# One graph-attention kernel on eight cores: idle matmuls on a zeroed tile, y squares of six groups on ScalarE, contiguous blocks in HBM, a new order of the work

## What was changed

- A new tile `idle` is zeroed by VectorE. TensorE multiplies it by itself into the unused 254 columns of a PSUM bank of O (`keep_warm`, two matmuls each): 10 times before the first transposes, 6 times before the transposes of the queries, and 18 times more at beats of the table.
- The squares of y are summed by ScalarE for groups 2 to 7 and by VectorE for groups 0 and 1; before it was groups 4 to 6 on ScalarE.
- x, y, y transposed and adj are laid out on the host so that each group is one contiguous block; the sizes of the DMAs are the same.
- SyncE's loads take their order from a table. All groups of x now stand ahead of most of adj, and the first group of y transposed stands ahead of x.
- All other tables have new numbers. Code for three options that no table uses here (squares of x on ScalarE, float32 values with float16 keys, `low_keys`) is added.

```diff
-F32_GROUPS = 3
 F32_STEPS = (16, 17, 20, 31)
+F32_KEYS = (0, 1, 2)
+F32_VALUES = (0, 1, 2)
+WARM = 2
+WARM_FIRST = 10
+WARM_SECOND = 6
...
 TENSOR_AT = dict(
-    turn_keys=[None, 4, 4, 33, 46, 54, 69, 72],
-    turn_att=[107, 136],
-    project=[110, 143],
-    turn_q1=[124, 161],
-    products=[35, 44, 52, 59, 71, 76, 93, 93, 96, 96, 100, 117, 120, 120, 126, 131, 159, 163, 180, 184, 194,
-        200, 219, 231, 237, 240, 256, 257, 286, 286, 287, 287],
+    warm=[-68, -68, -56, -56, -56, 31, 94, 111, 125, 125, 125, 257, 260, 262, 262, 294, 294, 294],
+    turn_keys=[None, 4, 14, 29, 43, 47, 61, 68],
+    turn_att=[110, 137],
+    project=[111, 139],
+    turn_q1=[125, 164],
+    products=[40, 40, 51, 62, 68, 76, 81, 93, 99, 99, 103, 123, 123, 124, 125, 132, 153, 166, 178, 190, 194,
+        209, 212, 230, 230, 246, 249, 250, 250, 250, 250, 254],
...
+    split_yv=[121, 127, 151, 158, 204, 204, 222, 271],
-    square_y=[None, None, None, None, 142, 180, 198, None],
+    square_y=[None, None, 96, 122, 124, 139, 147, 179],
...
+    stats_x=[None, -70, -70, -64, -54, -47, -30, -19],
+    low_keys=[None, None, None, None, None, None, None, None],
-    sum_y=[58, 70, 81, 88, None, None, None, 204],
-    max_y=[111, 111, 120, 123, 132, 197, 197, 222],
+    sum_y=[63, 80, None, None, None, None, None, None],
+    max_y=[103, 103, 103, 120, 135, 142, 172, 172],
...
-    inv_y=[158, 174, 176, 228, 246, 261, 287, 287],
-    rstd_1=[212, 279],
-    len_1=[169, 231],
+    rstd_x=[-61, -51, -45, -39, -26, 32, 53, 91],
+    inv_x=[-70, -37, 0, 1, 96, 102, 102, 103],
+    inv_y=[124, 136, 145, 157, 263, 263, 263, 286],
+    rstd_1=[122, 216],
+    len_1=[107, 201],
+)
+
+DMA_AT = dict(
+    x=[None, 4, 4, 17, 33, 47, 47, 60],
+    adj=[59, 103, 160, 161, 168, 172, 179, 186],
+    w=[26],
+    y=[178, 178, 199, 248, 270, 287, 294, 296],
+    yT=[-63, 114, 180, 187, 207, 265, 284, 284],
...
-                sp.dma_start(rows[:, group(g), 0:D], x_keys[:, group(g), :]).then_inc(x_in[g], 16)
+                sp.dma_start(rows[:, group(g), 0:D], x_keys[g]).then_inc(x_in[g], 16)
 
             def load_adj(g):
-                sp.dma_start(adj[:, group(g), :], adjT[:, group(g), :]).then_inc(adj_in[g], 16)
-
-            sp.dma_start(x_res[:, 0:GT // 2, :], x_own[:, 0:GT // 2, :]).then_inc(x_in[0], 16)
-            load_x(1)
-            load_x(2)
-            load_adj(0)
-            load_x(3)
-            load_adj(1)
-            for g in range(4, NG):
-                load_x(g)
-                load_adj(g - 2)
-            sp.dma_start(w_T[:, :], WT).then_inc(w_in, 16)
-            for g in range(NG):
-                if g < NF:
+                sp.dma_start(adj[:, group(g), :], adjT[g]).then_inc(adj_in[g], 16)
+
+            def load_w():
+                sp.dma_start(w_T[:, :], WT).then_inc(w_in, 16)
+
+            def load_y(g):
+
+                if fp32_values(g):
                     sp.wait_ge(products_done, last_with[g] + 1)
                 else:
                     sp.wait_ge(*split_low(g))
                 sp.wait_ge(x_ss, g + 1)
-                sp.dma_start(rows[:, group(g), 0:D], y_keys[:, group(g), :]).then_inc(y_in[g], 16)
+                sp.dma_start(rows[:, group(g), 0:D], y_keys[g]).then_inc(y_in[g], 16)
+
+            def load_yT(g):
                 if g >= YSLOTS:
                     sp.wait_ge(yT_lo, g - YSLOTS + 1)
-                sp.dma_start(y_T[:, g % YSLOTS, :], yT[:, cols(g)]).then_inc(yT_in[g], 16)
-                if g < 2:
-                    load_adj(NG - 2 + g)
+                sp.dma_start(y_T[:, g % YSLOTS, :], yT[g]).then_inc(yT_in[g], 16)
+
+            sp.dma_start(x_res[:, 0:GT // 2, :], x_own[:, 0:GT // 2, :]).then_inc(x_in[0], 16)
+            for beat in BEATS:
+                for g in due(DMA_AT["x"], beat):
+                    load_x(g)
+                for g in due(DMA_AT["adj"], beat):
+                    load_adj(g)
+                for _ in due(DMA_AT["w"], beat):
+                    load_w()
+                for g in due(DMA_AT["y"], beat):
+                    load_y(g)
+                for g in due(DMA_AT["yT"], beat):
+                    load_yT(g)
...
+            issued = [-1]
...
+                issued.append(i)
+
+            def keep_warm(first=False):
+
+                if issued[-1] == NS - 1:
+                    return
+                h = int(last_of[0, 0] <= issued[-1] < last_of[0, 1])
+                if issued[-1] >= last_of[0, 1]:
+                    pe.wait_ge(att_ready, 1)
+                for n in range(WARM):
+                    nc.tensor.matmul(O[:, h, FREE:512], idle[:, 0:P], idle[:, 0:512 - FREE], start=first and n == 0,
+                                     stop=True, skip_group_check=True)
+
+            pe.wait_ge(idle_ready, 1)
+            for n in range(WARM_FIRST):
+                keep_warm(n == 0)
             pe.wait_ge(ident_ready, 1)
             pe.wait_ge(twos_ready, 1)
             turn_keys(0)
             spread_rows()
+            for _ in range(WARM_SECOND):
+                keep_warm()
             turn_q0()
             for beat in BEATS:
                 for i in step_of(beat):
                     scores(i)
+                for _ in due(TENSOR_AT["warm"], beat):
+                    keep_warm()
...
+            nc.vector.memset(idle[:, :], 0.0).then_inc(idle_ready, 1)
             stats_x(0)
...
+    G, T = N // Q, Q // P
+    two_layers(nc, dram("x_keys", [G, P, T, D]), dram("x_own", [P, T, D]), dram("y_keys", [G, P, T, D]),
+               dram("yT", [G, D, Q]), dram("adjT", [G, P, T, Q]), dram("WT", [D, D]), dram("bias", [D]), dram("b", [1]),
                dram("out", [P, Q // P, D], "ExternalOutput"))
...
+    groups = lambda a: np.ascontiguousarray(a.reshape(-1, Q // P, P, a.shape[1]).transpose(0, 2, 1, 3))
     WT = np.ascontiguousarray(W.T)
     maps = []
     for c in range(NCORES):
         order = np.roll(np.arange(N), -c * Q)
         xc, yc = x[order], y[order]
-        maps.append({"x_keys": tiles(xc), "x_own": tiles(xc[:Q]), "y_keys": tiles(yc),
-                     "yT": np.ascontiguousarray(yc.T), "adjT": tiles(adj[c * Q:(c + 1) * Q][:, order].T),
+        maps.append({"x_keys": groups(xc), "x_own": tiles(xc[:Q]), "y_keys": groups(yc),
+                     "yT": np.ascontiguousarray(yc.reshape(-1, Q, D).transpose(0, 2, 1)),
+                     "adjT": groups(adj[c * Q:(c + 1) * Q][:, order].T),
```

More of the change, by code:

```diff
@@ L51 @@
 )
 SCALAR_AT = dict(
[L54 to L59, removed]
-        None, None, None, None, None, None, None, None, None, None],
-    split_yT=[72, 97, 123, 123, 126, 133, 153, 178],
-    split_yv=[72, 101, 115, 126, 126, 162, 210, 213],
@@ L63 @@
-    square_y=[None, None, None, None, 142, 180, 198, None],
[L64 to L67, removed]
+    square_x=[None, None, None, None, None, None, None, None],
+    rectify_x=[None, None, 2, None, None, None, None, None],
+    split_x=[None, None, None, 15, 30, 33, 40, 49],
+    copy_q0=[-67],
+    split_q0=[-49],
+    copy_keys=[None, 7, 23, 28, 43, 48, 54, 68],
+    exps=[7, 18, 27, 28, 33, 46, 49, 65, 71, 79, 83, 89, 98, 111, 115, 122, None, None, None, None, None, None,
+        None, None, None, None, None, None, None, None, None, None],
@@ L68 @@
+    split_yT=[79, 81, 112, 122, 126, 126, 134, 161],
+    split_yv=[121, 127, 151, 158, 204, 204, 222, 271],
+    square_y=[None, None, 96, 122, 124, 139, 147, 179],
+    copy_att=[97, 133],
+    copy_att_T=[103, 135],
+    split_q1=[123, 154],
+    values_0=[-30],
 )
 VECTOR_AT = dict(
[L71 to L80, removed]
-    sum_y=[58, 70, 81, 88, None, None, None, 204],
-    max_y=[111, 111, 120, 123, 132, 197, 197, 222],
-    low=[None, None, None, None, None, None, 50, 62, 70, 75, 86, 98, 100, 115, 116, 121, None, None, 151, 167,
-        None, 177, 188, 198, 198, 218, 222, 236, 237, 240, 241, None],
@@ L85 @@
[L85 to L97, removed]
+    low_keys=[None, None, None, None, None, None, None, None],
+    low_yT=[89, 93, 105, 124, 124, 126, 128, 185],
+    low_yv=[124, 124, 143, 167, 200, 233, 237, 247],
+    low_q0=[-34],
@@ new lines @@
+    stats_x=[None, -70, -70, -64, -54, -47, -30, -19],
+    mean_x=[None, -66, -65, -53, -47, -37, -10, -3],
+    var_x=[-70, -65, -54, -49, -33, -32, -1, 15],
+    norm_x=[None, -53, -52, -32, -10, 4, 8, 28],
+    square_x=[None, -45, -31, -16, 22, 24, 45, 54],
+    low_x=[None, None, None, -24, 12, 12, 27, 39],
+    scale_x=[-55, -32, -19, 4, 33, 35, 61, 64],
+    sum_y=[63, 80, None, None, None, None, None, None],
+    max_y=[103, 103, 103, 120, 135, 142, 172, 172],
+    low=[None, None, None, None, None, None, 55, 70, 74, 74, 83, 89, 99, 111, 112, 123, None, None, 154, 158,
+        None, 180, 190, 192, 208, 212, 217, 225, 238, 242, 242, None],
@@ L98 @@
+    sum_1=[95, 127],
+    residual=[96, 128],
+    stats_1=[100, 128],
+    mean_1=[103, 129],
+    square_1=[109, 131],
+    max_1=[111, 135],
+    make_q1=[119, 140],
+    low_q1=[121, 145],
+    half_1=[129, 194],
```

(105 more changed lines are left out.)

## What the kernel has to compute

```python
h = jnp.maximum(_layernorm(x, axis=-1), 0.0)
# layer 0 on h
y = jnp.linalg.norm(h, axis=-1, keepdims=True)
A = h @ h.T / (y @ y.T) * b
A = jnp.exp(jnp.tanh(A / 8.0) * 8.0) * adj
A = A / jnp.sum(A, axis=-1, keepdims=True)
x = x + (A @ h) @ W.T + bias

h = jnp.maximum(_layernorm(x, axis=-1), 0.0)
# layer 1 on h and the given L1_gnn_y
cos = _l2norm(h) @ _l2norm(L1_gnn_y).T
P = jax.nn.softmax(cos + (1.0 - adj) * -1e10, axis=-1)
x = x + 0.5 * (P @ L1_gnn_y) + 0.5 * h
```

## The kernel as it stood

| | before |
|---|---|
| time, median of 3 runs | 135.11 us (134.77 to 136.22) |
| time of the profiled execution | 135.7 us |
| span of its slowest core (core 1) | 134.2 us |
| spans of the 8 cores | 129.9 to 134.2 us |
| PE busy | 109.9 us, 82% |
| DVE busy | 115.6 us, 86% |
| ACT busy | 89.5 us, 67% |
| POOL busy | 39.0 us, 29% |
| DMA moved | 15.23 MB, mean 114 GB/s |

### Its profile

One profiled execution on the slowest core, in us unless ns is written; L12 is line 12 of the kernel. 1 busy time (PEld: TensorE's weight loads), 2 busy tenths in 40 slices (PEclk: granted clock), 3 DMA queues, 4 the chain that ended last, 5 costly groups with the idle time before them and its releaser, 6 DMA issues.

```text
span 134.2 us, 3478 instructions; the slowest of 8 cores (129.9 to 134.2 us)
## 1 busy us (share of the span) xinstructions
PE 109.9 (82%) x1062; PEld 90.0 (67%) x1062; DVE 115.6 (86%) x353; ACT 89.5 (67%) x191; POOL 39.0 (29%) x42
## 2 busy tenths in 40 slices
PE   0143979899399999999893998999999929999990
PEld 0122343476389998999692996989999514778980
DVE  0757699997999899999999699999999947879953
ACT  2115179999489999999899378967988145335100
POOL 4051474653163311000007660070000990500000
PEclk9999999999869999999999599999999995999999
DMA  3788999992393096890022008100000000000002
GB/s 85 179 245 241 327 349 297 339 359 107 77 272 125 19 269 217 220 295 8 0 76 88 2 6 189 46 0 5 0 0 7 0 0 0 5 0 0 5 0 81
DMA packets 10966, 15.23 MB, mean 114 GB/s; under 512 B 579, under 2 KB 8900, under 8 KB 9924
## 3 DMA queue, kind: packets, MB, share of 16 engines
q1 hardware_dynamic: 10512, 14.62, 36.1%
q10 hardware_dynamic: 436, 0.39, 0.8%
HBM read 14.75 MB, written 0.26 MB: 112 GB/s over the span
## 4 chain that ended last, share of the span: by engine, by line
PE 36%; DVE 21%; issue 17%; DMA 8%; ACT 8%; POOL 4%; SPq 1%; DVEq 1%; ACTq 0%; POOLq 0%
DMA rows<-x_keys 8%; PE S L375 5%; PE S L377 5%; PE S L376 5%; PE O L410 5%; PE O L412 5%; PE O L414 5%; DVE wts_lo L722 4%; POOL key_scale L903 4%; PE O L405 3%; ACT wts L510 3%; DVE squares L647 3%; DVE wts L715 2%; DVE squares_y L685 2%; DVE rows L615 2%
## 5 line engine op out<-in xcount | busy, mean ns | idle before, releaser
L715 DVE TENSOR_TENSOR wts<-adj,wts 128x1024 f32<-128x1024 f32 x32 | 38.8, 1217 | 4.1 <-ACT wts L517 4.0
L410 PE MATMUL O<-vals,wts 128*128 128x129 f16 x176 | 32.3, 227 | 2.3 <-DVE wts_lo L722 2.3
L517 ACT ACTIVATE wts<-S,key_scale 128x256 f32<-128x256 f32 (+1 forms) x52 | 23.1, 538 | 14.4 <-PE O L414 7.1
L412 PE MATMUL O<-vals,wts 128*128 128x128 f16 x176 | 32.2, 224 | 0.0
L414 PE MATMUL O<-vals,wts_lo 128*128 128x129 f16 x176 | 32.1, 225 | 0.0
L375 PE MATMUL S<-q_T,keys 128*128 128x256 f16 (+1 forms) x92 | 27.4, 298 | 3.0 <-ACT wts L517 2.9
L377 PE MATMUL S<-q_T,keys 128*128 128x256 f16 (+1 forms) x92 | 27.4, 298 | 0.0
L376 PE MATMUL S<-q_T,keys 128*128 128x256 f16 (+1 forms) x92 | 27.4, 298 | 0.0
L722 DVE TENSOR_TENSOR wts_lo<-wts 128x1024 f16<-128x1024 f32 x22 | 26.5, 1218 | 0.0
L903 POOL TENSOR_TENSOR key_scale<-sq_len,neg_half 128x4 f32<-128x4 f32 x8 | 14.4, 1803 | 40.7 <-DVE sq_len L692 40.7
L510 ACT ACTIVATE wts<-S,key_scale 128x256 f32<-128x256 f32 (+1 forms) x52 | 23.3, 532 | 0.6 <-PE S L377 0.6
(11 more groups left out here) (84 smaller groups left out, 139.1 us busy)
## 6 DMA issues: line engine op xcount, KB each, us to landing
adj<-adjT SPq DMA_DIRECT2D x8, 1024.0 KB, 14.1
rows<-y_keys SPq DMA_DIRECT2D x8, 256.0 KB, 3.9
y_T<-yT SPq DMA_DIRECT2D x8, 256.0 KB, 4.2
rows<-x_keys SPq DMA_DIRECT2D x7, 256.0 KB, 11.4
out<-x_res ACTq DMA_DIRECT2D x2, 128.0 KB, 1.7
x_res<-x_own SPq DMA_DIRECT2D x1, 128.0 KB, 2.6
x_res<-x_own ACTq DMA_DIRECT2D x1, 128.0 KB, 2.8
w_T<-WT SPq DMA_DIRECT2D x1, 64.0 KB, 11.5
```

Of the source, the lines that this page charges most:

```text
L410: nc.tensor.matmul(o, hi[:, c], v[:, 0, 0:D + 1], start=first and j == 0 and u % HALF == 0, stop=False, skip_group_check=True)
L412: nc.tensor.matmul(o[:, 0:D], hi[:, c], v[:, 1, 0:D], start=False, stop=False, skip_group_check=True)
L517: last = nc.scalar.activation(e[:, c], S[i % 2][:, c], ACT.Exp, scale=key_scale[1][:, t0 + j:t0 + j + 1])
L715: nc.vector.tensor_tensor(w, adj[:, t0:t0 + n, u0 * P:(u0 + un) * P], w, ALU.mult).then_inc(wts_ready, 1)
```

## Expected

Bounds: x's arrival in the opening, VectorE through most of layer 0, TensorE's half rate after standing. Gains 2 + 0.7 + 2 + 2.5 = 7.2 us, less 1 us for waits and idle matmuls, gave 129.0 us, range 124.5 to 133.5 us.

## Measured

Run time went down by 5.6%.

The kernel after takes 127.38 us (median of 4 runs, 127.17 to 128.82), the kernel before 135.17 us beside it (134.77 to 136.22). The ratio is 0.9435, with a 95% interval of 0.9348 to 0.9523: faster by 7.8 us. A ratio leaves out executions of either kernel that were some per cent long on one die whatever the kernel, so it is not exactly the quotient of two medians.

What follows compares the result with a forecast made beforehand.

Steps and rivals of the forecast that it cites:

- x ahead of adj: In the opening, x's rows come earlier and VectorE starts their statistics earlier; net 2 us after the y block's cost.
- First scores at full rate: In the opening, idle matmuls remove about 1.9 us from the first scores; VectorE's key preparation hides part, leaving 0.7 us.
- Three groups of y squares off VectorE: Twelve squares leave VectorE for ScalarE: at most 3.7 us, counted as 2 us with overlap.
- The late root: Late in layer 1, asking earlier for GpSimd's 5.00 us root hides a good part; 2.5 us together with idle matmuls.
- Idle matmuls hold the clock in that late stretch: Late in layer 1, score matmuls after the root take 0.43 instead of 0.22 us; idle matmuls prevent this, within 2.5 us.
- 1 us off for new waits: Deduction of 1 us for new waits of the new order and for idle matmuls in TensorE's queue.
- The feared other side, 137 us: At the layers' seam, reordered loads and longer ScalarE queue starve VectorE, losing the opening's gain; slower by over 1%: 0.09.

## Review

### Why the prediction was right, and where its terms were off

The time, 127.4 us, lies in the forecast range of 124.5 to 133.5 us, 1.6 us below the likeliest case of 129.0 us. The main cause of the outcome is the new order of the loads and of the engines' pieces. It acts at two places, and each is shown by runs:

- **In the last quarter.** The kernel before asked for the inverse root of y group 5 at 104 us, behind a small operation that stood too late in VectorE's order; GpSimd took 5.00 us for it, ScalarE stood 4.65 us, TensorE stood 2.93 us and came back at half rate. With that operation alone moved, by one number in a table, the kernel before took 130.59 us instead of 135.94 us, ratio 0.9643 (0.9589 to 0.9696).
- **In the opening.** All groups of x but the last are loaded ahead of adj, and VectorE prepares more of it before its first mask. With the two loaded in turns again, the kernel after took 134.67 us. With x ahead of adj alone, the kernel before took 132.47 us instead of 135.94 us, ratio 0.9780 (0.9720 to 0.9839).

The product of the two ratios got in the kernel before is 0.943, as large as the whole change (0.9435). That is not proof that the rest is worth nothing: in the kernel after the six late steps take 3.2 us less, not the 4.4 us that the moved root alone gave there, and the new order brings waits of its own. Nor does a run separate the new order of VectorE's pieces in the opening from the rest; it is read from the traces.

Point by point:

- **x ahead of adj, forecast 2 us.** Right in kind. Alone it gave 3.0 us by the ratio (the block of y transposed, which the whole change puts ahead of x, was not in that run). But the forecast took the earlier rows as one more term, while in the kernel after they are a condition: its engines ask for all of x early, and without the new load order it loses 7.3 us. The first mask even comes 2.5 us later than before; the lead is 4.8 us at the mask of step 9. Part of it is idle time of VectorE, which up to there falls from 7.2 to 4.5 us (median of the cores), and part is work moved behind that step. The Trainium skill, in "DMA: Bandwidth & Descriptors", section "Queues, rings and completion order", says that each DMA engine consumes the descriptors of a ring in ring order; the traces are in line with it, as the groups of x took 11.4 us (median) from issue to landing with 1 MB loads of adj among them, in either kernel, and 6.1 us with x in front.
- **First scores at full rate, forecast 0.7 us.** The rows behaved as forecast: four score instructions took 1.88 us with idle matmuls in front and 3.75 us without them. Of that, 1.7 us is seen at the first mask and 0.9 us at the last; the median time differs by 0.5 us (127.88 us without idle matmuls), which the intervals do not resolve. VectorE's work hides the rest, as the forecast had it.
- **Three groups of y squares off VectorE, forecast 2 us.** Too large. With them put back the kernel took 128.41 us, 1.0 us more by the medians with overlapping intervals.
- **The late root, forecast 2.5 us.** Too small. The forecast had it that all engines stand for the 5.00 us of this root; in fact ScalarE stood for 4.65 us, TensorE for 2.93 us and VectorE for 1.68 us, and for the matmuls at half rate behind it the forecast relied on idle matmuls. With this root alone asked for earlier, the kernel before fell by 4.8 us (3.6% of 135.2 us): VectorE and TensorE ran from 106 to 122 us without any idle time, and the six steps up to the last mask took 16.4 us instead of 20.8 us. In the whole change the same six steps took 17.6 us, a gain of 3.2 us against the 2.5 us forecast.
- **Idle matmuls hold the clock in that late stretch.** This step failed. Without any idle matmul the kernel after needed the same 17.6 us from the mask of step 25 to the last one, at a granted clock of 0.995 to 1.000 over the whole span of its 8 cores. In the kernel before the granted clock was 0.82 from 110.5 to 120 us, after TensorE had stood: its matmuls ran first at the lower of its two levels, 1.2 GHz, and then at 2.4 GHz (0.43 us and 0.22 us for one score matmul). With the late root moved and no idle matmul, that kernel shows 1.00 from 106 to 122 us. The Trainium skill, in "TensorE: Matmul & The Clock Gate", section "What's actually happening", says that the default state is throttled and that activity releases it. The opening agrees: the first four score instructions took 3.75 us without idle matmuls in front and 1.88 us with them.
- **1 us off for new waits.** There were two, both on the chain. The last load of adj is issued at 40.38 us and VectorE stands for 2.49 us on the slowest core, less on the others (0.5 us as the median). In layer 1, at 87 us, ScalarE has stood for 1.21 us behind a root of 2.55 us. No run removed either wait alone, so their price at the end of the kernel is not measured.
- **Contiguous blocks, not priced.** Laid out so in the kernel before, with nothing else changed, they gave 133.72 us, ratio 0.9900 (0.9804 to 0.9995). Why loads of equal packets would land sooner is left open; the trace only shows adj at 12.8 us instead of 14.1 us.
- **The feared other side, 137 us,** by a VectorE starved at the seam of the layers, did not come: between steps 12 and 16 the kernel after gains 1.3 us.

### What to carry to other kernels

When an engine waits for a tiny operation on another engine, look at what stands in front of that operation in program order before adding anything: here its input had been ready for 6 us, and asking for it earlier, by one number, brought 3.6%. Load order and work order are one decision: the whole change with the old load order had a ratio of 0.9954 (0.9904 to 1.0005), the new load order with the old pieces 0.9780 (0.9720 to 0.9839). Where TensorE slows down after it has stood, remove the cause of the standing first: here nothing was then left for the idle matmuls to hold but the opening.

### What the runs showed of the hardware

GpSimd's power operation on 128 x 4 values has no fixed price. It took 1.00 us at its shortest and 6.65 us at its longest on the slowest core of the kernel after. In the kernel before it took 5.00 us while VectorE ran an almost unbroken row of operations with two inputs in SBUF (from 103.91 us on), and 1.00 us at 109.70 us, while VectorE stood for most of it. GpSimd's timeline in the kernel after shows two rows of four roots each:

```profile
71.27 5.84 POOL L991 TENSOR_TENSOR key_scale<-sq_len,neg_half 128x4 f32<-128x4 f32 x4
...
84.39 11.48 POOL L991 TENSOR_TENSOR key_scale<-sq_len,neg_half 128x4 f32<-128x4 f32 x4
```

The second row took twice as long. ScalarE waited 1.21 us for its first root; the root of 6.65 us behind it held up nobody, for its result was wanted later. With only the late root of the kernel before asked for earlier, the root of 128 x 2 values behind it took 4.00 us beside a busy VectorE, where the same one took 0.69 us before, with VectorE standing.

The traces of all eight kernels of this case, 8 cores each, hold 1536 roots of 128 x 4 values. The 416 beside which VectorE ran no tensor_tensor operation took 1.00 to 1.33 us, VectorE busy with other work or not. The 768 that had such an operation beside them for at least half of their time took 1.00 to 6.84 us. The Trainium skill, in "GPSIMD Engine Reference", section "Specifications", says that GpSimd's SBUF interfaces are shared with VectorE and contended by VectorE's instructions with two SBUF inputs. The traces agree: a long root occurs only beside such operations. But many roots beside them stay short, and what decides that is open. The practical side is that a root on the chain can cost 1 or 5 us, so it is best asked for with 5 us to spare.
